# Two-layer graph network on one core: the sync engine's queue waits, after each slot release, for the landing two groups on instead of four

### What does this kernel compute?

```python
msg = h[edge_src] + relvectors[edge_rel]                       # layer 0
red = segment_sum(msg, edge_dst)
x = layernorm(x + gru_cell(red, x, w_ih, w_hh, b_ih, b_hh))
deg = segment_sum(ones, src)                                   # layer 1, src and dst with loops added
vals = rsqrt(deg)[src] * rsqrt(deg)[dst]
x = layernorm(x + segment_sum(vals * (x @ W.T)[dst], src))
```

### What was edited?

Only the order of waits and increments on SP changes; every engine executes the same other work. At the start two groups are announced instead of four. In the loop each release is followed by the announcement of the group two places on: slots (s + 2) mod 4. The last two groups are announced after the loop. Both layers use the function.

```diff
             def groups(n, table, count, ring, h, steps):
 
-                for s in range(ring):
-                    arrived(n, 0, s, h)
+                arrived(n, 0, 0, h)
+                arrived(n, 0, 1, h)
                 sp.wait_ge(s_plan_rd, n + 1)
                 with sp.Fori(0, count // ring - 1) as i:
                     for s in range(ring):
                         done = sp.value_load(table[0:1, bass.ds(i * ring + s, 1)], min_val=1, max_val=steps)
                         sp.wait_ge(s_mm[n], done)
                         sp.sem_inc(s_free[n], 1)
-                        arrived(n, i + 1, s, h)
+                        arrived(n, i + (s + 2) // ring, (s + 2) % ring, h)
+                for s in range(2, ring):
+                    arrived(n, count // ring - 1, s, h)
```

### What did one profiled run look like?

How to read it: one execution, slowest core, us unless ns; L and a number is a source line. 1 busy time by engine, 2 the same in 40 slices (tenths; PEclk the granted TensorE clock), 3 DMA queues, 4 the chain that set the end, 5 groups by cost and what they waited for, 6 DMA issues and landing times.

```text
span 3612.6 us, 54758 instructions
## 1 busy us (share of the span) xinstructions
PE 2355.0 (65%) x10115; PEld 1738.9 (48%) x10116; DVE 1758.6 (49%) x2976; ACT 798.3 (22%) x3009; POOL 1663.6 (46%) x1820
## 2 busy tenths in 40 slices
PE   1666776877664776788866666666666676555551
PEld 1555554555443654455545444445445454444441
DVE  6665656665555652466654443544435344222225
ACT  3000000222222650233343221422224222000002
POOL 4555555555555555200044444444444444444442
PEclk6888888898886887899988888988879888888885
DMA  3233333333322222233222222222222222222222
GB/s 99 78 109 107 109 104 107 110 104 105 109 86 72 77 81 76 78 96 96 93 63 63 62 64 64 64 64 62 63 63 64 63 64 64 64 63 62 64 63 87
DMA packets 124981, 287.96 MB, mean 80 GB/s; under 512 B 30910, under 2 KB 58550, under 8 KB 124940
## 3 DMA queue, kind: packets, MB, share of 16 engines
q0 software_dynamic: 80016, 219.06, 20.7%
q1 hardware_dynamic: 30884, 42.82, 3.8%
q10 hardware_dynamic: 14040, 25.61, 2.0%
HBM read 254.51 MB, written 32.85 MB: 80 GB/s over the span
## 4 chain that ended last, share of the span: by engine, by line
POOL 20%; DMA 18%; issue 16%; PE 5%; DVE 5%; SPq 4%; ACT 1%; POOLq 0%; DVEq 0%; ACTq 0%
POOL rows L519 20%; DMA rows<-gdram,ids 16%; SPq L374 3%; DMA rows<-in_x_dram,ids 2%; PE ps L1532 2%; PE ps L1504 1%; PE ps L1503 1%; DVE rows L936 1%; DVE rows L938 1%; DVE rows L937 1%; PE ps L1524 1%; DVE st L940 1%; ACT rows L1268 1%; DVE rows L976 0%; PE ps L1386 0%
## 5 line engine op out<-in xcount | busy, mean ns | idle before, releaser
L1386 PE MATMUL ps<-rows,onehot 128*128 x5632 | 1663.7, 455 | 931.2 <-SPq L365 772.7
L1386 PEld LDWEIGHTS ps<-rows,onehot 128*128 128x128 f32 x5632 | 1236.6, 227 | 1313.5 <-issue 1074.5
L519 POOL DMA_INDIRECT rows<-gdram,ids x832 | 790.5, 950 | 762.9 <-SPq L376 539.5
L519 POOL DMA_INDIRECT rows<-in_x_dram,ids x832 | 794.1, 954 | 528.0 <-SPq L376 289.1
L748 DVE TENSOR_TENSOR sums<-sums,ps 128x256 f32 (+1 forms) x552 | 234.5, 425 | 1503.7 <-PE ps L1386 1489.2
L699 DVE SCALAR_TENSOR_TENSOR onehot<-tkey,node_p,ps 128x512 f32<-128x512 f32 (+1 forms) x556 | 494.0, 889 | 39.6 <-issue 36.1
L1235 ACT ACTIVATE rows<-rows,a 128x128 f16<-128x128 f16 x624 | 190.7, 388 | 878.0 <-DVE rows L692 878.0
L692 DVE TENSOR_TENSOR sums<-ps,sums 128x800 f16<-128x800 f32 (+1 forms) x157 | 217.4, 1412 | 5.1 <-issue 5.1
L1235 ACT ACTIVATE rows<-rows,b 128x128 f16<-128x128 f16 x624 | 189.4, 386 | 0.0
L530 POOL TENSOR_TENSOR rs<-ve,neg_half 128x1 f32 x49 | 26.6, 543 | 323.4 <-DVE ve L943 323.4
L1183 ACT COPY sums<-ps 128x256 f32<-128x256 f32 x49 | 18.3, 373 | 667.3 <-PE ps L1435 667.3
(11 more groups left out here) (266 smaller groups left out, 1861.1 us busy)
## 6 DMA issues: line engine op xcount, KB each, us to landing
xpd<-sums ACTq DMA_DIRECT2D x48, 384.0 KB, 3.0
rows<-xpd SPq DMA_DIRECT2D x48, 384.0 KB, 3.2
rows<-in_x_dram,ids POOLq DMA_INDIRECT x832, 2.8
rows<-gdram,ids POOLq DMA_INDIRECT x832, 2.8
xt<-in_x_dram ACTq DMA_DIRECT2D x48, 128.0 KB
xt<-in_x_dram SPq DMA_DIRECT2D x48, 128.0 KB, 2.1
gdram<-sums SPq DMA_DIRECT2D x48, 128.0 KB
out_dram<-sums SPq DMA_DIRECT2D x6, 896.0 KB
```

What stands on the lines that cost most here:

```text
L519: pool.indirect_dma_start(rows[:, at:at + D], None, source, bass.IndirectOffsetOnAxis(ap=ids[:, p, s * h + k:s * h + k + 1], axis=0)).then ...
L1386: prod = M.matmul(ps[:, h, 0:width], onehot[:, u, k, :], rows[:, bass.ds(at + k * stride, width)], start=(k == 0), stop=(k == q - 1))
```

### How long did it take before?

| | |
|---|---|
| median of the runs | 3610.2 us |
| profiled execution, its own time | 3614.37 us |
| span of the profiled execution | 3612.6 us |
| mean granted TensorE clock | 0.851 |
| PE busy | 2355.0 us, 65% |
| DVE busy | 1758.6 us, 49% |
| POOL busy | 1663.6 us, 46% |
| ACT busy | 798.3 us, 22% |
| mean DMA | 80 GB/s |

### What was expected?

Gather supply was taken as the bound, PE idling 772.7 us for announcements because releases queue behind landings on SP. Gains of 306 us in layer 0 and 446 in layer 1 sum to 752, giving 2865 after rounding; range 2800 to 2980.

### Faster or slower?

The kernel now needs 19.8% less time.

| | |
|---|---|
| before, median | 3610.44 us (3609.35 to 3613.27, four runs) |
| changed kernel, median | 2898.4 us (2889.83 to 2900.75, four runs) |
| ratio | 0.8023 (95%: 0.8005 to 0.804) |
| profiled execution, its own time | 2900.75 us, span 2899.0 |
| mean granted TensorE clock | 0.925 (before 0.851) |

The kernel is 712 us faster, 33 us less than the 745 that the forecast of 2865 stands for. The profile's page of the changed kernel begins with the span and the busy time of each engine. Lines of the code are two higher from the loop on, so L748 of before is L750 now.

A forecast was written before the change was run, and what follows sets the result against it.

The forecast's parts named there:

- The mechanism: SP's queue: release g+1 waits behind landing g+4, requested by release g; with four slots, only one group is in flight.
- three chunks of 335 us: Layer 1's three 100-step chunks beside the next chunk's permutation: 1006 us together against 1294 before, 288 us gained.
- the single iterations: Layer 1, twenty four-step iterations with one permute per chunk: a DVE, ACT, PE chain sets 13.37 us each, 267 in all.
- Counting: Layer 0's first 52 steps from 156.4: supply-bound, ending at 486 with group 40 landed at 480.5 plus about 5.
- Placing: Layer 0's next 52 steps: own pace would end at 840, supply at 846 with group 76 landed at 841 plus 5.
- The permute stage: Layer 0's 24 steps with a permute each: 7.14 us per step, 23 pitches taking 164 us, ending at 1055.
- The cross-check: PE's 772.7 us of waiting for announcements, as what perfect supply could remove, compared with the summed gain of 752.
- The first (the consumers keep up everywhere): Both layers: consumers match POOL's pace, taking 1020 us off to reach 2590; chance 7 in 100.
- The second (a low clock inside the chain): Layer 1's 60 single-permute iterations: PE at half clock adds 3.7 us each, giving 3087, or 2976 for half; chance 18 in 100.
- The third: Gathers in both layers issue more slowly with several groups in flight: at 1.98 us each, 3756; chance 1 in 100.
- The fourth (SP waits for PE instead, nothing gained): SP's queue: waits for PE replace waits for landings, so the time stays 3610; chance 1 in 100.
- the tie of the announcement to PE: SP announces group g+2 after PE ends group g: free if 1.6 us fits one group's work, at least 5.01.

The follow-up runs named there:

- experiments 1 to 3: Against the kernel before: the change in layer 1 alone, 3173.74 us; in both layers with landing three groups on, 2897.03 us; with one group on, 2905.12 us.
- experiment 4: Changed kernel with PE's batch in layer 1's single-permute iterations behind the fourth walk step instead of the third: 2715.74 us.
- Experiment 7: Changed kernel with two unread f32 matmuls of 512 columns ahead of every second batch's wait in layer 0's looped permute stage: 2885.05 us.
- Experiment 6: Changed kernel with the batch one walk step later in both layer 1's single-permute iterations and layer 0's permute stage: 2674.77 us.
- experiments 3 and 8: Each release followed by the very next group's landing: on the kernel before, 2905.12 us; on the changed kernel with both layers' batches late, 2704.49 us.
- experiment 5: Kernel before, with PE's batch in layer 1's single-permute iterations behind the fourth walk step: 3612.57 us.

### Why was the prediction right, and where it was off?

**The mechanism holds.** Each release stood behind the landing that the release just before it had asked for. SP's waits turned over as forecast, POOL issues without a pause in the counting steps (one gather every 1.25 us, 0.6 us of waiting for slots in 344), and experiments 1 to 3, which change nothing but the order on SP, show that this order is the cause.

**Layer 1 is right, each term within 4 us.** The forecast had three chunks of 335 us and a last one of 258; measured are 336.1, 341.2, 337.3 and 253.8. The first twelve steps of a chunk take 47 to 51 us (47 forecast), the single iterations 269 to 271 (267), what is behind them 18 to 20 (21). The permutes of single iterations stand 13.31 to 13.48 us apart, 57 of 57 (13.37 forecast), and experiment 4 shows that the chain sets this. The layer gives 439.5 us (446 forecast).

**Layer 0 gives 275 us instead of 306.** Its last accumulation is at 1194.6, forecast 1164. The 31 us are:
- Counting ends at 495 instead of 486. The steps without a wait keep their pace (6.13, 6.73, 5.77 and 6.72 in turn), so the supply holds it, as forecast, and it was on time: group 40 landed at 481.4, forecast 480.5. The term that failed is the 5 us allowed behind that landing. Two steps, 58 and 59, use group 40, and the first list below shows them: the last one is summed 13.5 us after the landing.
- Placing ends at 851 instead of 846: 5 us late and no longer 9, because POOL issued on through the stretch between: group 76 landed at 846.5, forecast 841. The second plan takes 50 us instead of 45; why is not settled.
- **The permute stage takes 182 us instead of 164. This is the term that was mis-sized.** I took 7.14 us per step from three steps of the earlier trace rows, among the fastest of their stage. The window of PE alone over those steps in the kernel before, and a batch and a walk step in it, are shown below the list: PE had the upper of its two clock levels throughout. Over the whole stage of before the granted clock was 0.90 and a step took 178.4 / 23 = 7.76 us; after the change they are 0.84 and 182.2 / 23 = 7.92. So the stage was not waiting for its groups even before, and the change had nothing to give it: its list of waits in the kernel before, last below, has 2.0 us in front of an announcement and 36.4 in front of ACT. Experiment 7 shows what the clock does in it: at 0.98 the stage takes 167.4, near the forecast, although the extra matmuls are in it. Experiment 6 shows that the place of the batch holds it too: 138.0.
- The stretch behind it and the last 16 steps take 1 and 2 us more than forecast.

The changed kernel: the last gather of group 40 (the median landing comes 2.8 us after the issue), then the walk steps 58 and 59 on PE and their sums on DVE.

```profile
478.61 0.95 POOL L521 DMA_INDIRECT rows<-in_x_dram,ids  x1 [0.30 <-issue]
...
481.75 6.27 PE L1388 MATMUL ps<-rows,onehot 128*128 x16 [5.45 <-DVE rows L713]
...
490.93 3.83 PE L1388 MATMUL ps<-rows,onehot 128*128 x16
...
494.90 0.44 DVE L750 TENSOR_TENSOR sums<-sums,ps 128x272 f32 x1 [1.82 <-PE ps L1388]
```

The kernel before, in the three steps of the earlier trace rows: the window of PE (length, busy, clock, DMA share, GB/s), then a batch and a walk step.

```profile
1299.00:1321.00 22.00, 16.38 (x96) 1.00 0.25 72
```

```profile
1307.44 1.60 PE L1472 MATMUL ps<-sums 128*128 128x208 f16 x16 [1.47 <-ACT sums L1235]
1309.43 3.93 PE L1386 MATMUL ps<-rows,onehot 128*128 x16 [0.40 <-issue]
```

Against these 1.60 and 3.93 us stand the 2.95 and 5.34 of experiment 7's first timeline. In the changed kernel PE idles about 3.2 us or more in front of eleven batches, and at all eleven the batch or the walk step behind it is slow; in the kernel before it does so in front of ten, and at eight. On the average the steps of the changed kernel lost 0.8 us against the 7.14.

The kernel before, waits in its stage with a permute per step (window 1142 to 1321):

```profile
PE ps L1472 <- ACT sums L1235: 36.4, 12, 4.8
...
PE ps L1386 <- SPq L365: 2.0, 2, 1.7
```

The node stage takes 1 us more, the end is unchanged. 275.3 + 439.5 - 1.2 = 713.6 us between the two profiled executions, against 752 in the sum.

**The cross-check agreed by luck.** It set PE's 772.7 us of waiting for announcements beside the 752. Those waits fell by 662 us only, but PE's busy time fell by 214 as well, and its waits for other engines grew, so that its idle time in all is 500 us less: 500 + 214 = 714. The waits alone do not give the gain.

**The rivals.** The first (the consumers keep up everywhere) fell at the chain: the kernel comes down to 2716 and 2675 us only when the batches behind it are moved (experiments 4 and 6). The second (a low clock inside the chain) did not happen where I put it: over the three chunks of layer 1 the clock is 0.98. It stands in layer 0's permute stage, which I had given no such risk and where it stood before the change too; the price there is 8 to 15 us by experiment 7. The third fell: with POOL issuing back to back the medians are 946 ns against 949, and the longest of 1664 is 1362. (Its price also took 1620 gathers where the stretches that it adds up hold 800 + 832 = 1632; that changes nothing here.) The Trainium skill (SBUF — State Buffer, section "SBUF: two separate sides") has the descriptors of a DMA issued from GpSimd wait while DVE runs an instruction in a mode that takes the shared port pair. With DVE busy for 60% of the span this trace shows no gather held up; how much of DVE's work runs in such a mode it doesn't tell. The fourth (SP waits for PE instead, nothing gained) is half true: SP does wait 1249 us for PE, and the kernel is 712 us faster all the same: where SP waits for PE, the groups are no longer what PE waits for.

**A step that held although its price was wrong.** I wrote that the tie of the announcement to PE costs nothing as long as 1.6 us fit into a group's work. That is true at distance two. The price itself was read from the wrong side: for PE it is 0.2 us per group, as experiments 3 and 8 show, so that even distance one loses only 7 us here.

### What carries over to other kernels?

When one in-order queue both hands back buffers and reports arrivals, look at what stands ahead of each hand-back: if it is the arrival that the hand-back just before has asked for, only one request is ever under way, however many slots the ring has, and no engine's busy time shows it. Then follow one iteration through its engines for the next limit: the chain of 13.4 us was worth nothing while the supply was slower (experiment 5) and 183 us afterwards (experiment 4). A pace read from a few steps holds only at the clock that those steps had: set it beside the average of its whole stage first (7.14 against 7.76 us here).

### What did the runs show of the hardware?

- POOL sends an indirect gather of 128 rows every 1.25 us, 946 ns of it the gather's own, also through 344 us without a pause. Transfers kept up: in the counting steps the DMA share rose from 0.35 to 0.47, with 143 GB/s, and a gather's landing still comes 2.8 us (median) after its issue; the longest is 6.2 us, before 4.1.
- SP announced a group 0.11 us after its last landing; with the next entry read from the table, its release came 0.86 us after that landing, and POOL's next gather 0.8 us later.
- PE's granted clock rose in nearly every stage with the supply, 0.851 to 0.925 in the mean: PE's busy time for the same matmuls fell by 214 us.
- In the stage where PE idled 3.21 us in front of a batch, batch and walk step took 2.95 and 5.34 us; where it did 1.88 us of added work and idled 1.50, 1.60 and 3.93. The two added matmuls per two steps made the stage 8 to 15 us shorter. In layer 1's iterations, with a median of 1.85 us in front of a batch, the clock was 0.98 without any help.
